# A new order of every engine's steps, with the same instructions

**Trace summary.** The page is one execution under the profiler, slowest core; times in us unless marked ns, Lnnn a source line. Parts: engine busy times, 40 slices in busy tenths (PEclk is TensorE's granted clock), DMA queues, the critical chain, the costliest instruction groups (busy, mean ns, idle before and its releaser), DMA issues.

```text
span 777.5 us, 12115 instructions; the slowest of 8 cores (764.7 to 777.5 us)
## 1 busy us (share of the span) xinstructions
PE 629.8 (81%) x4162; PEld 419.6 (54%) x4162; DVE 448.4 (58%) x1480; ACT 430.3 (55%) x845; POOL 108.8 (14%) x98
## 2 busy tenths in 40 slices
PE   3857767676998899895875879996888787788996
PEld 1446667543785468664642128984532364115996
DVE  3865877768567876877686033137790279204314
ACT  2799999611552055241378945542117557794652
POOL 1203896913001000100000000001000000000000
PEclk9885999997788888888797999999977999599999
DMA  9921633400000000000000000000000000000000
GB/s 268 328 65 31 113 80 91 93 2 0 1 0 1 1 0 1 28 1 2 2 1 4 1 1 1 2 1 27 1 2 3 1 1 2 2 2 0 1 1 16
DMA packets 8372, 22.93 MB, mean 29 GB/s; under 512 B 936, under 2 KB 3384, under 8 KB 7928
## 3 DMA queue, kind: packets, MB, share of 16 engines
q1 hardware_dynamic: 6888, 10.11, 5.8%
q10 hardware_dynamic: 1424, 12.04, 4.8%
HBM read 21.60 MB, written 0.39 MB: 28 GB/s over the span
## 4 chain that ended last, share of the span: by engine, by line
PE 54%; DVE 18%; ACT 10%; issue 8%; POOL 5%; DMA 4%; SPq 0%; ACTq 0%; DVEq 0%; POOLq 0%
PE bank L2104 7%; PE bank L2091 7%; PE bank L1492 6%; PE bank L1224 5%; PE bank L1941 5%; ACT arena L1990 4%; PE bank L1234 4%; POOL arena L829 4%; DVE arena L1853 3%; PE bank L1917 2%; DMA arena<-rows_dram 2%; DVE arena L822 2%; PE bank L495 2%; DVE arena L1198 1%; PE bank L1802 1%
## 5 line engine op out<-in xcount | busy, mean ns | idle before, releaser
L456 POOL TENSOR_TENSOR small<-small,mhalf 128x2 f32<-128x2 f32 x30 | 21.3, 711 | 595.5 <-DVE small L443 595.5
L1990 ACT ACTIVATE arena<-bank 128x1024 f32<-128x1024 f32 (+3 forms) x96 | 82.7, 918 | 15.9 <-PE bank L1921 8.3
L829 POOL TENSOR_TENSOR arena<-arena 128x1024 f32<-128x1024 f32 x32 | 74.7, 2363 | 50.5 <-DVE arena L822 45.9
L822 DVE TENSOR_TENSOR_SCAN arena<-arena,bank 128x1024 f32<-128x1024 f32 x32 | 71.2, 2272 | 17.2 <-PE bank L769 16.8
L2120 ACT ACTIVATE arena<-bank,weights 128x256 f32<-128x256 f32 x128 | 54.7, 473 | 47.7 <-PE bank L2091 47.1
L2104 PEld LDWEIGHTS bank<-weights,arena 128*128 128x128 f32 x512 | 64.9, 191 | 3.6 <-issue 0.8
L2104 PE MATMUL bank<-weights,arena 128*128 128x128 f32 x512 | 65.6, 274 | 0.6 <-DVE arena L2134 0.6
L2091 PE MATMUL bank<-arena,weights 128*128 128x256 f32 x256 | 64.9, 382 | 1.1 <-ACT arena L2120 1.1
L1492 PE MATMUL bank<-arena,weights 128*128 128x256 bf16 (+1 forms) x480 | 56.9, 269 | 10.3 <-issue 6.0
L1965 DVE RECIPROCAL arena<-bank 128x16 f32<-128x16 f32 x12 | 2.9, 252 | 105.3 <-PE bank L1950 105.3
L2134 DVE SCALAR_TENSOR_TENSOR arena<-bank,arena 128x128 f32<-128x128 f32 x64 | 19.3, 346 | 71.6 <-PE bank L2104 71.5
(11 more groups left out here) (323 smaller groups left out, 1161.2 us busy)
## 6 DMA issues: line engine op xcount, KB each, us to landing
arena<-rows_dram SPq DMA_DIRECT2D x32, 256.0 KB, 3.9
weights<-in_wts ACTq DMA_DIRECT2D x1, 6612.0 KB, 33.5
consts<-in_consts ACTq DMA_DIRECT2D x1, 1256.5 KB, 16.0
weights<-in_wts ACTq DMA_DIRECT2D x1, 1032.0 KB, 13.8
arena<-in_tables SPq DMA_DIRECT2D x8, 128.0 KB, 2.2
weights<-in_wts ACTq DMA_DIRECT2D x1, 960.0 KB, 10.4
rows<-in_rows ACTq DMA_DIRECT2D x1, 896.0 KB, 35.6
weights<-in_wts ACTq DMA_DIRECT2D x1, 609.0 KB, 7.9
```

Of the source, the lines that this page charges most:

```text
L822: v.tensor_tensor_scan(ar(s, RING + 2048 + 1024 * (n % 3), 1024), ar(s, RING + 1024 * (n % 2), 1024), product(s)[:, :], 0.0, ALU.mult, ALU ...
L829: g.tensor_tensor(BX(s, n), BX(s, n), CB(s, n).unsqueeze(1).to_broadcast([P, 2, T]), ALU.mult).then_inc(c.raises("state_c"), 1)
L1990: a.activation(quad_probs(s, kt, two, n), both_banks(s, 0, n), ACT.Exp, scale=SCORE_SCALE).then_inc(c.drains(1), 1)
```

**Timings so far.**

| what | before |
|---|---|
| time, median of 3 runs (range) | 773.38 us (773.06 to 773.63) |
| profiled execution | 779.34 us |
| its slowest core's span | 777.5 us |
| spans of the eight cores | 764.7 to 777.5 us |
| mean granted TensorE clock, core 4 (slowest), core 7 (fastest) | 0.883, 0.915 |
| PE busy | 629.8 us (81%), 4162 instructions |
| DVE busy | 448.4 us (58%), 1480 |
| ACT busy | 430.3 us (55%), 845 |
| POOL busy | 108.8 us (14%), 98 |
| DMA, mean over the span | 29 GB/s, nearly all of it in the first 160 us |
| chain that ended last, by engine | PE 54%, DVE 18%, ACT 10%, issue 8%, POOL 5%, DMA 4% |

**Task.**

```python
x = x + mamba_both_directions(layernorm(x))   # 16 states per channel, a scan over 512 rows, 2 x 256 channels
x = x + experts_dense(layernorm(x))           # 8 experts 128-256-128, layer norm and exact gelu, top 2 weighed
x = x + linear_attention(layernorm(x))        # elu+1 features, 16 heads of 8
x = x + experts_dense(layernorm(x))
x = x + retention(layernorm(x))               # rotary, decay mask, group norm, silu gate
x = x + attention_experts(layernorm(x))       # softmax attention, router, 8 experts 128-512-128, gelu
x = x + latent_attention(layernorm(x))        # causal softmax attention on rotary q and k
x = x + attention_experts(layernorm(x))
```

**Modification.** Only the strings in `TURNS` change, on all five engines. Each has the same count of each digit as before, so each flow puts out the same steps in its own order, with the same instructions, operands and waits; what changes is how the flows are interleaved on each engine. Some stretches stay as they were. The diff, cut: of the vector and scalar strings only two pairs of rows are kept.

```diff
 
 TURNS = {
     "sync":
-        "100110101101100110001110100001101101010010101101001",
+        "100111100101010110010001100111010101010010101100101",
     "vector":
-        "010010101120110012022023102010103131100000030111212311123101010101010110100010011010101010001110100010011101000111101022"
-        "123321310311313131312303132131312111210113010202020000102020010000111111102011000000000000100011111111111001110100101111"
...
+        "011010010201011012022230102001103311011000003011131113222101010101010110001010101011010010001110110000011101000111101022"
...
     "scalar":
-        "010021010110011100202213012003000103121031031013210321113210101100111001100111100110000001101010011101001100101110000110"
...
+        "010200110001110102102120312003000103121031031013210321113211101100011100100111100010001101010100101001100111100100100110"
...
     "tensor":
-        "010100111020122320320003111023130302311321323210101011010100101100111010100100001011010010101011100101011000100111010011"
-        "010010110111011000111111101111111000011000000000000000010010111111111110111010110000000011111110000000010100110001000100"
-        "111111000000001000111100011111111011101011001111111011011110101100000000001001111111010100100000100010000110010011101010"
-        "010101110101100110010101001010100111010100111010111011001100011101101010001101011010010010110110000011001010110100110100"
-        "101100110010011010110010111001001010101011001010101001010000010101011100101001001010001100100010100001011010100110001001"
-        "110011001101111111111110100000000011111111111100010001101001101001100101101001101010001100110111001101010001101001100101"
-        "011001101011001001100100111101010100101100011110101101011110101001010010011110010100101101101001001100111000001110010110"
-        "100101101001100110100110100101100110110000101010111010010010100101011101011001010011100100011110101100011101000001001001"
-        "0101110100100010100011011100110111",
+        "010100102110122230320003112013130302311321323210101101001101010100111010010001011010100101001011110100001010100111010011"
+        "010010101111011000111111101111101011001000000010000000010100111110011111011110110000000011111010010000010100110001000100"
+        "111111000000000100110101011111111010111010111101110111011101101100000000001001111111011000000001010010010010010011110010"
+        "100110110101100110010011001010010111001110010101111011001100101101101010001101011010010010110110000011001010110100110100"
+        "101100110100110100110010110100101010101011001010101100010001000111011100010101010000010001001001100011000100010011010110"
+        "011101101100111111111111000000000011111111110110001001110010101001101001101001100101001010110111001101010001101001100101"
+        "011001101010110010110001011101010100101100111011000111011110110001010010101110010100101101101001001101011000001110010101"
+        "100101100101100101100101100101100110110000101010111010010010100101011010110011010111000110101100110000110010101001000100"
+        "0011110100011101010100111100100111",
     "gpsimd":
-        "010123101010110010110100011010010110010100110001110001011000011101101001",
+        "011023101001100101110010100101011010010100110001110001011000110101101001",
 }
```

More of the change, by code:

```diff
@@ L152 @@
     "sync":
-        "100110101101100110001110100001101101010010101101001",
+        "100111100101010110010001100111010101010010101100101",
     "vector":
-        "010010101120110012022023102010103131100000030111212311123101010101010110100010011010101010001110100010011101000111101022"
-        "123321310311313131312303132131312111210113010202020000102020010000111111102011000000000000100011111111111001110100101111"
-        "010010000110100101000000011000110111000001101110220220220001020202030202030130100203010113132101231013131313113131101000"
@@ L158 @@
[L158 to L161, removed]
@@ L162 @@
-        "100101101101100010110111011101100010100100100101011110101100000000111100001111001101100001330323332332323233232223222212"
-        "010100101010010000100111111",
-    "scalar":
-        "010021010110011100202213012003000103121031031013210321113210101100111001100111100110000001101010011101001100101110000110"
[L166 to L170, removed]
@@ new lines @@
+        "132321312301131313311313130121321312011311100000002012202001000001111212010100100000000011001110111110101101111000101111"
+        "010010000010011011000000011000101110000101101110220220220001020202030202030103010203010212131310310133111131113131100001"
+        "100131311111011011110011011110110011110100110101010100000110010101011101111111100000000000100000000010001110110011100011"
+        "100101110110100010101010101010101010101010101010101001100001111010010101011100010110101111011001001101111011101001000001"
@@ new lines @@
+        "101000110111110011000000011011000101101010100110013302323323222223323223333222301010001010100000100000011011110100110110"
+        "010000001111011100111111111010011000111001010010101011001011000110110010100001111110100011101001001011101100101010101010"
+        "110101101101100010110110101110110100010010100101011110101100000001101010000111101101100001333330323322223323233222322122"
+        "010101001010100000100111111",
+    "scalar":
+        "010200110001110102102120312003000103121031031013210321113211101100011100100111100010001101010100101001100111100100100110"
+        "101231111111101100101000010010000000011110111011111000000110001021300000100011011111101011110101101011011011110000000001"
+        "111100100000001110101011001010011001101011111001100101011101000101011010100101101100000110010101010101010101010011010101"
+        "010101010321100010010012103110010100000100110001110000001110001011101110111111100001001111100110101010011010010101010101"
+        "010101011010100110101010101110010111101010100010111010100011011010100110101100000111001010101010101010101101001010100101"
+        "0103100101011001120131002111010100110100000101001001001101011011010111001",
```

**Predicted.** With no instruction added, only idle time ahead of each stage's pace-setting engine, or TensorE's clock, could move the time. About 4 us off in the full attentions, zero elsewhere: 773.4 - 4 = 769.4 us, 8 chances in 10 for 760 to 781.

**Outcome.** Run time went down by 0.7%.

The kernel takes 766.91 us (median of 6 runs, 764.92 to 770.25) against 773.20 us before (772.66 to 773.63): a ratio of 0.993, 95% interval 0.9904 to 0.9955, so 6.3 us or 0.7% faster. In some executions the cores of a die run at a lower clock, and on the chip of the first four experiments this spread the kernel before itself from 774 to 832 us; so stretches of single cores are compared there, at like clock.

A forecast was written before the change was run, and what follows sets the result against it.

The forecast's parts named there:

- faster: Whole kernel: faster by over 0.2%, chance 0.50; within 0.2% had 0.18, slower by over 0.2% had 0.32.
- the sum: Whole kernel: 773.4 - 4 = 769.4 us, with the gain in the two full softmax attentions and nothing elsewhere.
- no instruction is added: Whole kernel: time can move only through idle time ahead of a stage's pace-setting engine, or through TensorE's clock.
- the mamba scan gives nothing: Mamba scan: ACT busy 77.41 us of 84 and 39.20 of 40, 7.4 us idle in all; gain put at zero.
- the second dense experts give nothing: Second dense experts: PE busy 74.31 us of 80 at a granted clock of 0.81; gain put at zero.
- all of the room lies in the two full attentions: Two full softmax attentions: PE idle 20.1 and 17.9 us, 38 together; a tenth, about 4 us, was estimated as gain.
- shorter waits of the score matmul: Full attentions: waits for the exponential emptying the bank, 49.1 us in 62 and 14.6 in 26; some should shorten.
- a denser TensorE: TensorE: a denser PE could be held at 0.81 of its clock for longer, taking back part of the gain.

The follow-up runs named there:

- the first four experiments: New order in mamba alone, everywhere but mamba, dense experts alone, retention to last attention alone: 791.05, 778.71, 781.45, 790.51 us, beside 784.67 for the kernel before.

**Why the prediction was right.**

Forecast were 769.4 us, 760 to 781, and "faster" at 0.50. Measured were 766.91 us against 773.20: direction and range held, and the gain was 6.3 us where 4 were named. That the sum came near is in part luck, as most of the gain came in blocks that it put at zero.

The main cause of the measured outcome: idle time of starved engines was removed in several blocks after the scan, the most of it in the causal attention, which took 84.7 us instead of 87.0 at the same granted clock of 0.86. With only its steps up to the row maxima reordered it took 85.2 us, and with only those from the exponentials on 86.4 us, so about 1.8 and 0.6 us. The second full attention gave 1.3 us; a single exchange in it, a score step ahead of a value product, gave 1.2 by itself, together with a return of TensorE's clock to its higher level that came earlier (0.92 instead of 0.90). The second dense experts gave 0.5. With retention and the first dense experts (below) the blocks give 5.3 to 5.6 us at like clock; the median core of the profiled executions gained 7.6.

- That no instruction is added, so only idle time and clock can move: held. Busy time of each engine changed by at most 2.2 us (ACT, of 430).
- That the mamba scan gives nothing, since ACT is busy 94 us in 100 of the 124 us that were read there: held. With the new order in the mamba block alone, that block took 167.3 to 170.3 us on cores at a high clock, against 167.9 to 170.0.
- That the second dense experts give nothing, since TensorE is full there: nearly; 57.3 became 56.8 us. The reading came from the slowest core, at a clock of 0.81; on core 0, at 1.00, TensorE was busy 51.2 of 57.2 us.
- That all of the room lies in the two full attentions, 4 us of it: this step was mis-sized and misplaced. The term measured 1.4 us (0.1 in the first, 1.3 in the second, medians of eight cores). The largest gain, 2.3 us, came in the causal attention, which the sum put at zero without a reason; retention (50.8 to 48.7 us) and the first dense experts (66.9 to 64.7) were put at zero too.
- That the gain shows as shorter waits of the score matmul for the exponential that frees its bank: failed for the most part. On the slowest cores these waits were 49.1 us in 62 before and 48.9 in 64 after (weight loads), 14.6 and 12.0 us (matmuls). The wait that mattered is the other way round: ACT idle for a score that stands behind a value product of 1.04 to 1.89 us in TensorE's program, and VectorE idle 0.27, 0.17 and 0.68 us for a score mask. The Trainium skill, page "PSUM — Partial Sum Buffer", section "Engine vs sequencer instructions", says that matmuls start and complete in program order; the traces agree: in the kernel before (core 0, second full attention), the score at 662.25 us started only at the end of the value product that took 1.89 us from 660.42.
- That a denser TensorE could be held longer at a low clock: not seen as a cost of the whole change. In the second full attention the mean clock rose from 0.90 to 0.92. But part of the medians' gain is clock: retention took 48.7 us on all eight cores of the kernel after, while with the old mamba order ahead of it the same new order took 50.6 us on four cores and 49.0 on two (old order: 50.9 us on three cores, 49.3 on three). On the cores with 50.6 and 50.9 us the clock fell to its lower level some 10 us into the block and again after 40, on those with 49.3, 49.0 and 48.7 us only after 36 to 41. The mean hides this (0.87 and 0.88 for 50.9 us, but 0.87 also for one 48.7). Between cores of like falls retention gains 0.3 to 0.6 us. The first dense experts gain 0.8 us between two cores at 0.88 (65.5 to 64.7) and the rest of their 2.2 comes with the clock.

The pairs of cores at a low clock are not what the change cured. With the new order everywhere but in the mamba block, two cores still ran the first experts at 0.76 (70.2 instead of 64.9 us) and the second at 0.81 (63.5 instead of 56.8). In the profiled executions the slowest core of such a pair spanned 11 us more than the median core before (777.5 beside 766.3) and 6 us more after (765.1 beside 758.7), so the slowest cores' difference of 12.4 us overstates what the order does, and the timed 6.3 us may hold a share of it as well. How large that share is stays open, and with the new order from retention to the last attention alone, all six executions had cores at a low clock and took 1.2% more than the kernel before. Which steps give the first experts their 0.8 us is open too: the router order alone took 64.4 and 65.2 us at 0.87, the expert steps alone 65.2 to 67.6, and the old order 64.9 to 67.3, all at 0.87.

**What to carry to other kernels.**

With two interleaved flows on in-order engines, put the short step that feeds the next engine ahead of the long step that nobody waits for yet; one such exchange was worth 1.2 us in 87, order and clock together. Look for it not by the pace-setting engine's largest wait, but at the gaps of the engine that it feeds, in every block, also those whose totals look full. Where the clock of single cores moves the kernel by more than the change does, cut the span at a recurring step and compare blocks at like clock: with the dense experts' new order alone the kernel's time left the sign open (ratio 0.9928 to 1.0051), while their second block, 57.3 us, showed a gain of 0.6 at the same clock of 1.00.

**What the runs showed of the hardware.**

Where the clock falls at the same places, the length of a block repeats within 0.3 us from core to core and from run to run: the second full attention in the old order took 87.5 to 87.8 us on all 24 cores of three profiled kernels. In other blocks what doesn't repeat is when TensorE's clock falls and rises. After an improved block this can come in the next one. With the causal attention's new row-maximum order, but its old exponentials, the clock fell on six of eight cores just ahead of the following attention, which starts at 610.60 us on core 0. Stretches of 3 us of one core (0) there; the last column but two is the granted clock:

```profile
604.00:607.00 3.00, 1.84 (x17) 1.23 (x13) 2.08 (x9) 1.05 (x3) 0.00 (x0) 1.00 0.00 0
607.00:610.00 3.00, 2.08 (x9) 1.57 (x10) 1.95 (x9) 0.18 (x1) 0.33 (x1) 0.55 0.00 0
610.00:613.00 3.00, 3.00 (x9) 1.24 (x8) 1.56 (x8) 0.15 (x1) 1.29 (x4) 0.50 0.00 0
```

TensorE was busy 1.84 of 3 us ahead of the fall from 1.00 to 0.55 and then 0.50, that is from the higher of its two levels to the lower. The attention took 89.3 us instead of the 87.7 of the same core before: of the 1.8 us gained in one block 1.6 were lost in the next. That the shorter block moved the fall is argued, not shown, as two cores had no such fall. The whole change has a smaller case: on cores 6 and 7 the causal attention took 85.1 us and the next one 87.2, on the other six that one took 85.9 to 86.4.

The Trainium skill, page "TensorE: Matmul & The Clock Gate", section "What's actually happening", says that how many matmuls run at the lower clock differs between runs of one kernel; these traces show the like for a block, as the first dense experts in the old order took 63.2 us at 0.93 in one kernel's run and 67.3 at 0.87 in another's.

A mean clock of 0.75 to 0.84 over a whole block cost 2 to 11 us (171.8 beside 167.9 to 170.0 us in the mamba block, 74.4 beside 63.2 in the last experts), in the mamba block, the dense experts or the last experts, and in either order. It came mostly on pairs of neighbouring cores: on 4 and 5 in the kernel before (second dense experts 63.9 us at 0.81, where cores 6 and 7 of the same die took 57.2 at 1.00), on 6 and 7 in the kernel after. The Trainium skill, page "TensorE: Matmul & The Clock Gate", section "Seeing it yourself", tells of a current limiter that takes the whole die to 13/16 of the clock. The level of 0.81 agrees. That it takes the whole die agrees in some blocks only (the four cores of one die at 0.75 to 0.77 in the mamba block, in the kernel with the attentions' new order alone; four at 0.83 or 0.84 in the last experts, in the kernel with the new mamba order alone); in most it was a pair.
